# Attention and experts on one core: maximum rows written by GpSimd, 32 operand rows a head, three direct projections, and ten matmuls of constants at the start

### Which function is being tuned?

```python
D, H, E, K, DFF = 128, 16, 8, 2, 512        # x is (2, 256, 128), the context is (2, 512, 128), float32
def _mha(q_in, kv_in, in_w, in_b, out_w, out_b):
    ...
    scores = einsum('bhqd,bhkd->bhqk', q, k) / sqrt(dh)          # dh = 8
    out = einsum('bhqk,bhkd->bhqd', softmax(scores), v)
    ...
q = _ln(x, sa_ln_g, sa_ln_b)
x = x + _mha(q, q, sa_in_w, sa_in_b, sa_out_w, sa_out_b)
qc, kv = _ln(x, ca_q_ln_g, ca_q_ln_b), _ln(ctx, ca_kv_ln_g, ca_kv_ln_b)
x = x + _mha(qc, kv, ca_in_w, ca_in_b, ca_out_w, ca_out_b)
h = _ln(x, moe_ln_g, moe_ln_b)
vals, idx = top_k(h @ router_w.T + router_b, 2)
x = x + (softmax(vals) * fc2(gelu(fc1(h))) of the two chosen experts).sum()
```

### What was edited?

- A head takes 32 operand rows, at row 32 j: the first 8 of them are free and the other 24 hold its parts. Rows 0 to 7 take the maxima of all four heads; in the copy of head j, rows 2 j and 2 j + 1 are kept by a mask of `col` and the others are zero.
- GpSimd writes the rows of maxima with `tensor_scalar` on 8 partitions, two heads a step, and zeroes them with `memset`; the 48 DMAs of maxima and the 4 of zeros are gone.
- Three projections (`DIRECT`: keys and queries of batch 0, groups 0 and 1 of self-attention, and queries of batch 0, groups 0 and 1 of cross-attention) are split by VectorE alone from PSUM, and their queries are written straight into `q_op` in four strips; their 16 DMAs are gone.
- Ten matmuls of a tile of ones are issued before the first transpose.
- Every engine's list has a new order; among others, the first cross pass 1 stands before the last self pass 2, `cut_w1` moves behind the self units, and `times_v` comes in pairs.

```diff
-ROWS = 3 * DH
+STRIP = 32
+MAX_ROWS = 8
+START_UP = 10
+DIRECT = (("cq", 0, 0), ("sk", 0, 0), ("sq", 0, 0),)
 # set_q, SyncE
-                at = slice(2 + ROWS * j, 2 + ROWS * (j + 1))
+                at = slice(STRIP * j + MAX_ROWS, STRIP * (j + 1))
 # SyncE
-            def set_max_rows(u, j):
-                _, _, groups = UNITS[u]
-                q, _ = operands(u)
-                wait_read(sp, ("m", u))
-                sp.dma_start(q[0:2, groups[0]:groups[-1] + 1, j, :].bitcast(F32),
-                             negmaxT[2 * j:2 * j + 2, u % 2, 0:L * len(groups)].rearrange("r (g c) -> r g c", c=L).bitcast(F32)
-                             ).then_inc(max_rows[u % 2][j], 16)
 # GpSimd
+            def zero_max_rows(b, i):
+                pool.wait_ge(s2_full, 16 * (b + 1))
+                nc.gpsimd.memset(q_op[0:MAX_ROWS, b, 2 * i:2 * i + 2, :, :].rearrange("p g j c -> p (g j c)").bitcast(F32), 0.0
+                                 ).then_inc(q_zero[b], 1)
+            def set_max_rows(u, k):
+                a, b, groups = UNITS[u]
+                gi, two = k // 2, 2 * (k % 2)
+                wait_read(pool, ("m", u))
+                if a:
+                    pool.wait_ge(q_zero[b], groups[0] // 2 + 1)
+                else:
+                    pool.wait_ge(wiped[b], groups[gi] + 1)
+                if a and k == 0 and ("cq", b, groups[0] // 2) in DIRECT:
+                    wait_read(pool, ("cq", b, groups[0] // 2))
+                for j in range(two, two + 2):
+                    nc.gpsimd.tensor_scalar(q_op[0:MAX_ROWS, b, groups[gi], j, :],
+                                            negmaxT[:, u % 2, L * gi:L * (gi + 1)].bitcast(F32),
+                                            col[0:MAX_ROWS, MAX_ROW + j:MAX_ROW + j + 1], 1.0, ALU.mult, ALU.mult
+                                            ).then_inc(max_rows, 1)
+            nc.gpsimd.tensor_scalar(w1_hi[:, 0], mhalf[:, 0:1].unsqueeze(2).broadcast_to([128, NC1, D]), -2.0, 1.0, ALU.mult, ALU.mult
+                                    ).then_inc(start_up_ready, 1)
-            add_self_bias(); first_parts("sq", 0, 0); norm_context(0); first_parts("sk", 0, 0); first_parts("sq", 0, 1)
-            first_parts("sk", 0, 1); norm_context(1); first_parts("sq", 1, 0); first_parts("sk", 1, 0)
+            add_self_bias(); power("c", 0); norm_context(0, 0); norm_context(0, 1); power("c", 1); norm_context(1, 0)
+            first_parts("sq", 0, 1); norm_context(1, 1); first_parts("sk", 0, 1); first_parts("ck", 0, 2)
...
+            set_max_rows(3, 2); set_max_rows(3, 3); first_parts("cq", 0, 1); zero_max_rows(1, 0); zero_max_rows(1, 1)
+            cut_w1(0); set_max_rows(4, 0); set_max_rows(4, 1); cut_w1(1); cut_w1(2); power("y", 1); add_cross_bias(1)
 # VectorE
+            def split_direct(kind, b, i, gi):
+                item, g, at = (kind, b, i), 2 * i + gi, slice(L * gi, L * (gi + 1))
+                which, mask, _, _ = split_parts(item)
+                m = misc[:, bank(item), at]
+                bias = BIAS + G * which + g
+                wait_full(dve, item)
+                link(nc.vector.tensor_scalar(own_part[:, :], m, col[:, bias:bias + 1], col[:, mask:mask + 1], ALU.add, ALU.mult))
+                if kind == "sk":
+                    last = nc.vector.scalar_tensor_tensor(k_self[:, b, g, :], m, col[:, bias:bias + 1],
+                                                          own_part[:, :].bitcast(F32), ALU.add, ALU.subtract)
...
+                for j in range(4):
+                    strip = slice(STRIP * j, STRIP * (j + 1))
+                    last = nc.vector.scalar_tensor_tensor(q_op[strip, b, g, j, :], misc[strip, bank(item), at],
+                                                          col[strip, bias:bias + 1], own_part[strip, :].bitcast(F32),
+                                                          ALU.add, ALU.subtract)
...
-            norm_latents(0); norm_latents(1); context_stats(0); split("sq", 0, 0); context_stats(1); split("sk", 0, 0)
-            split("sq", 0, 1); split("sk", 0, 1); maxima(0); maxima(1); maxima(2); split("sq", 1, 0); maxima(3); maxima(4)
+            norm_latents(0); norm_latents(1); split_direct("sk", 0, 0, 0); context_stats(0); split_direct("sq", 0, 0, 0)
+            split_direct("sk", 0, 0, 1); context_stats(1); split_direct("sq", 0, 0, 1); maxima(0); maxima(1); maxima(2)
+            split("sq", 0, 1); maxima(3); maxima(4); split("sk", 0, 1); maxima(5); maxima(6); maxima(7); split("ck", 0, 2)
 # TensorE
+            pe.wait_ge(start_up_ready, 1)
+            for n in range(START_UP):
+                mm(s1[:, 0, :], w1_hi[:, 0, 0, :], w1_hi[:, 0].rearrange("p k c -> p (k c)"))
-            fill("xT", 0); fill("sq", 0, 0); fill("sk", 0, 0); fill("sq", 0, 1); fill("sk", 0, 1); fill("xT", 1)
-            fill("vs", 0); fill("sq", 1, 0); pass1(0); pass1(1); pass1(2); fill("sk", 1, 0); pass1(3); pass1(4); pass1(5)
+            fill("xT", 0); fill("sk", 0, 0); fill("sq", 0, 0); pass1(0); pass1(1); pass1(2); fill("sq", 0, 1); fill("cT", 0)
...
+            pass2(24); fill("cq", 0, 1); pass2(25); pass2(26); times_v(10); times_v(11); pass2(27); pass1(32); pass2(28)
+            pass1(33); pass1(34); times_v(12); times_v(13); pass2(29); pass2(30); pass1(35); pass1(36); pass2(31); pass1(37)
```

More of the change, by code:

```diff
@@ L25 @@
 W1_STAGE = 2
-(SA_G, SA_B, CQ_G, CQ_B, CKV_G, CKV_B, MOE_G, MOE_B, SA_BV, CA_BV, LO_Q, LO_K) = range(12)
-BIAS = 12
+START_UP = 10
+(SA_G, SA_B, CQ_G, CQ_B, CKV_G, CKV_B, MOE_G, MOE_B, SA_BV, CA_BV, LO_Q, LO_K, MAX_ROW) = range(13)
+BIAS = MAX_ROW + 4
 FC1_B = BIAS + 4 * G
@@ L161, in xattn_moe @@
         negmax_ready = sem("negmax_ready")
-        max_rows = [[sem(f"max_rows{k}{j}") for j in range(4)] for k in range(2)]
+        max_rows = sem("max_rows")
+        strips = {n: sem(f"strips_{n[0]}{n[1]}{n[2]}") for n in DIRECT}
         s2_full, probs_ready = sem("s2_full"), sem("probs_ready")
@@ L191, in wait_split, with wait_max_rows @@
         def wait_split(eng, item):
-            eng.wait_ge(split_ready, SPLITS[item] + 1)
-        def wait_max_rows(eng, u, j):
-            eng.wait_ge(max_rows[u % 2][j], 16 * (u // 2 + 1))
+            if item in DIRECT:
+                wait_read(eng, item)
+            else:
+                eng.wait_ge(split_ready, SPLITS[item] + 1)
+        def wait_max_rows(eng, u, heads):
+            eng.wait_ge(max_rows, sum(4 * len(groups) for _, _, groups in UNITS[:u]) + heads)
         def split_parts(item):
@@ L264, in _ @@
[L264 to L268, removed]
@@ L290, in power, with norm_context @@
                 nc.gpsimd.tensor_tensor(rstd[:, n, 0:w], veps[:, n, 0:w], mhalf[:, 0:w], ALU.pow).then_inc(rstd_ready, 1)
-            def norm_context(b):
+            def norm_context(b, half):
                 n = NORMS[("c", b)]
-                power("c", b)
                 pool.wait_ge(rstd_ready, n + 1)
-                for t in range(4):
+                for t in range(2 * half, 2 * half + 2):
                     c = c_sb[:, 4 * b + t, :]
@@ L398, in take @@
                     if u >= 2:
-                        for j in range(4):
-                            wait_max_rows(act, u - 2, j)
+                        wait_max_rows(act, u - 2, 4 * len(UNITS[u - 2][2]))
                     nc.scalar.copy(negmaxT[:, u % 2, 0:n], m[0:8, 0:n]).then_inc(free, 1)
@@ L444, in _ @@
             act.wait_ge(ld_id, 16)
[L445 to L452, removed]
-            evacuate(1); exponentials(17); exponentials(18); take("ck", 1, 3); exponentials(19); exponentials(20)
@@ L474, in _ @@
-            take("gT", 1); gelus(21); gelus(22); gelus(23); gelus(24); gelus(25); gelus(26); gelus(27); gelus(28); gelus(29)
-            gelus(30); gelus(31)
+            wipe(0, 0); wipe(0, 1); wipe(0, 2); wipe(0, 3); take("xT", 0); wipe(1, 0); wipe(1, 1); wipe(1, 2); wipe(1, 3)
+            take("sq", 0, 1); take("cT", 0); take("sk", 0, 1); take("ck", 0, 2); take("cv", 0); take("xT", 1)
+            take("ck", 0, 1); take("sq", 1, 0); take("sq", 1, 1); take("m", 0); take("sk", 1, 0); take("vs", 1)
@@ new lines, in _ @@
+            exponentials(0); take("ck", 0, 3); exponentials(1); exponentials(2); take("vs", 0); take("sk", 1, 1)
+            exponentials(3); take("ck", 0, 0); take("m", 1); exponentials(4); exponentials(5); take("cT", 1)
+            exponentials(6); exponentials(7); exponentials(8); exponentials(9); evacuate(0); exponentials(10)
+            exponentials(11); take("ck", 1, 0); exponentials(12); exponentials(13); exponentials(14); exponentials(15)
+            take("ck", 1, 3); evacuate(1); take("m", 2); take("cv", 1); take("aT", 0, 0); exponentials(16); take("ck", 1, 1)
@@ new lines, in _ @@
+            exponentials(17); exponentials(18); exponentials(19); take("m", 3); exponentials(20); take("ck", 1, 2)
+            exponentials(21); take("yT", 0); exponentials(22); exponentials(23); exponentials(24); exponentials(25)
```

(101 more changed lines are left out.)

164 lines of the change are left out of this document (70 added, 94 removed).

### What did one profiled run look like?

One profiled execution on the slowest core, in us unless ns is written; L12 is line 12 of the kernel. 1 busy time (PEld: TensorE's weight loads), 2 busy tenths in 40 slices (PEclk: granted clock), 3 DMA queues, 4 the chain that ended last, 5 costly groups with the idle time before them and its releaser, 6 DMA issues.

```text
span 205.8 us, 3702 instructions
## 1 busy us (share of the span) xinstructions
PE 181.6 (88%) x1272; PEld 124.5 (61%) x1272; DVE 113.9 (55%) x281; ACT 123.8 (60%) x251; POOL 48.4 (24%) x68
## 2 busy tenths in 40 slices
PE   0297569999999958899989999999999999999994
PEld 0174357657364525345544445444599999999993
DVE  2283598999443158999849888433205243503212
ACT  4975306688879730055965776879863454955350
POOL 2199921259668530011200000010000010000000
PEclk9999978999999997999999999999999999999999
DMA  5911110134951001000011000000000000000000
GB/s 100 311 56 38 38 34 6 34 116 151 321 192 69 10 29 48 1 0 5 10 35 38 5 2 1 4 1 0 5 0 0 3 0 3 0 25 5 0 0 25
DMA packets 8282, 8.86 MB, mean 43 GB/s; under 512 B 1408, under 2 KB 5576, under 8 KB 8264
## 3 DMA queue, kind: packets, MB, share of 16 engines
q1 hardware_dynamic: 7560, 8.27, 13.0%
q10 hardware_dynamic: 704, 0.36, 0.7%
HBM read 6.60 MB, written 0.26 MB: 33 GB/s over the span
## 4 chain that ended last, share of the span: by engine, by line
PE 62%; POOL 9%; DMA 7%; DVE 6%; ACT 6%; SPq 5%; issue 3%; ACTq 1%; DVEq 0%
PE s L655 36%; PE avp L655 16%; PE misc L655 7%; DMA w_sb<-w_dram 4%; DVE negmax L516 4%; POOL c_sb L298 3%; POOL part L308 3%; DMA q_op<-q_rows 2%; SPq L249 2%; ACT q_op L405 2%; SPq L231 1%; POOL w_lo L315 1%; PE misc L695 1%; ACT flat L352 1%; SPq L258 1%
## 5 line engine op out<-in xcount | busy, mean ns | idle before, releaser
L516 DVE TENSOR_REDUCE negmax<-s 128x1 f32<-128x512 f32 (+1 forms) x96 | 60.9, 683 | 9.4 <-PE s L655 9.0
L413 ACT ACTIVATE probs<-s 128x512 f32<-128x512 f32 x96 | 54.0, 597 | 19.1 <-PE s L655 18.4
L423 ACT ACTIVATE probs<-s,col 128x256 f32<-128x256 f32 x64 | 25.6, 475 | 21.2 <-PE s L655 21.1
L655 PE MATMUL s<-k_cross,q_op 128*128 128x512 f32 x64 | 28.7, 472 | 2.3 <-DMA q_op<-q_rows 0.5
L290 POOL TENSOR_TENSOR rstd<-veps,mhalf 128x2 f32<-128x2 f32 (+1 forms) x8 | 6.3, 789 | 90.2 <-DVE veps L495 90.1
L655 PE MATMUL s<-q_op,k_cross 128*128 128x512 f32 x64 | 26.0, 434 | 0.3 <-ACT probs L413 0.2
L352 ACT ACTIVATE flat<-misc,col 128x256 f32<-128x256 f32 (+1 forms) x32 | 15.6, 525 | 16.0 <-PE misc L655 14.5
L655 PEld LDWEIGHTS s<-k_cross,q_op 128*128 128x128 f32 x64 | 12.2, 197 | 15.3 <-issue 7.1
L308 POOL TENSOR_SCALAR part<-flat,col 128x512 fp32r<-128x512 f32 x20 | 15.6, 788 | 22.4 <-ACT flat L352 22.4
L655 PE MATMUL s<-wT_hi,w_hi 128*128 128x256 f32 x64 | 19.7, 307 | 0.4 <-issue 0.4
L655 PE MATMUL avp<-probs,v_cross 128*9 128x256 f32 x256 | 19.6, 381 | 0.0
(11 more groups left out here) (92 smaller groups left out, 245.8 us busy)
## 6 DMA issues: line engine op xcount, KB each, us to landing
w_sb<-w_dram SPq DMA_DIRECT2D x16, 256.0 KB, 3.5
q_op<-q_rows SPq DMA_DIRECT2D x32, 48.0 KB
pw<-proj_dram SPq DMA_DIRECT2D x4, 256.0 KB, 6.6
c_sb<-ctx_in_dram SPq DMA_DIRECT2D x2, 256.0 KB, 8.2
q_op<-negmaxT SPq DMA_DIRECT2D x32, 2.0 KB
aw<-attn_w_dram SPq DMA_DIRECT2D x1, 256.0 KB, 8.1
q_op<-negmaxT SPq DMA_DIRECT2D x16, 4.0 KB
out_dram<-x SPq DMA_DIRECT2D x2, 128.0 KB, 1.8
```

The source lines that it names most:

```text
L413: nc.scalar.activation(probs[:, n % NP_TILES, :], s2[:, n % S2_BANKS, :], ACT.Exp, scale=SCALE).then_inc(probs_ready, 1)
L423: last = nc.scalar.activation(probs[:, 2 * (n % 3) + cp, L * q:L * (q + 1)], fc1_ring[f % 4][:, L * q:L * (q + 1)], ACT.Gelu, bias=c(FC1_B ...
L516: nc.vector.tensor_reduce(dst, scores, AXX, ALU.max, negate=True).then_inc(s1_read, 1)
L655: return nc.tensor.matmul(dst, lhsT, rhs, start=start, stop=stop)
```

### What were the times without the change?

| | |
|---|---|
| time, median of 3 runs | 208.47 us (207.74 to 209.35) |
| profiled execution | 207.61 us, span 205.8 us |
| PE (TensorE matmul) | 181.6 us busy, 88% of the span |
| PEld (weight load) | 124.5 us, 61% |
| DVE (VectorE) | 113.9 us, 55% |
| ACT (ScalarE) | 123.8 us, 60% |
| POOL (GpSimd) | 48.4 us, 24% |
| chain that ended last | PE 62%, POOL 9%, DMA 7%, DVE 6%, ACT 6%, SyncE's queue 5%, issue 3% |

### What was expected?

TensorE was taken as the limit over most of the span, with gains only where it idles: 208.5 - 4 (start) - 5 (passage to cross-attention) = 199.5 us, range 194.5 to 205.5.

### Faster or slower?

Run time went down by 6.1%.

The changed kernel took 196.46 us (median of 4 runs, 194.97 to 198.62), the kernel before 208.91 us beside it (median of 4). The ratio is 0.9388, 95% interval 0.9306 to 0.947: 6.1% faster. Now and then an execution of the same kernel comes out slower, and the ratios leave such runs out (here the one of 198.62 us; the other three have a median of 195.86 us) while the medians keep them. The profiled execution took 197.05 us, span 195.3 us; that of the kernel before took 207.61 us, so the two traces differ by 10.6 us where the medians differ by 12.5.

What follows compares the result with a forecast made beforehand.

Steps and rivals of the forecast that it cites:

- the start: First two 16 us windows: with GpSimd out of the first query and key pair, 4 of TensorE's 14.3 us idle come back.
- the passage to cross-attention: Between self and cross pass 2: early cross scores return about 4 us of TensorE idle, plus 1 us for clock and waits.
- the rest: Remaining span: TensorE already full with the same matmuls, so no gain; GpSimd's new rows fit in its idle time.
- First scores: At the start: first scores near 16.5 us instead of 19.43 us, a first maxima tile little earlier.
- The warm clock: At the start: TensorE's clock is warmed beforehand; no separate size given.
- GpSimd's load: GpSimd's new rows: an estimated 25 us of small operations that fit in its idle time.
- The prediction's way to the slow side: Zeroing and GpSimd's rows queue behind masks and norms, delaying each unit's pass 2 by 1 us: 211.5 us; slower 0.08.

### Why was the prediction right, and where its steps were wrong?

The direction was right, and the time, 196.5 us against 199.5 predicted, lies in the range of 194.5 to 205.5. The prediction took 4 us from the start and 5 us from the passage to cross-attention, and nothing from the rest.

**The main cause.** The kernel is 12.5 us faster because the new order of the lists and the new means, maxima written by GpSimd and direct projections, work together; neither brings it alone. With the old order, maxima written by GpSimd and the expert weights split later, the kernel took 208.2 us, no better than before (ratio 1.0004). With the new order, its pairs of value products and its ten matmuls on top, but all projections masked by GpSimd and placed by DMA, it took 203.7 us, 4.5 us less. With the three direct projections it is the changed kernel, 196.5 us, 7.2 us less again. All the old means in the new order gave 217.8 us, slower than the kernel before. Single things taken out of the changed kernel cost much too: with maxima by DMA it took 215.1 us, with the pairs apart 202.9 us, with the early cross scores put back behind self-attention 200.6 us. The losses are not to be added up; each removes what the others stand on. How the direct projections would do in the old order was not tried.

**The start, 4 us predicted: right in size by luck, wrong in its reason.** The first self pass 2 (the second round of scores) came at 33.9 us and not at 37.6, 3.7 us earlier. The prediction put this down to the first query and key projections that bypass GpSimd. With those undone the first self pass 2 still came at 33.8 us. With the maxima by DMA it came at 36.7 us, after a wait of TensorE of 3.8 us, so 2.8 us of the 3.7 hang on the shorter way of the maxima; and that way pays only in the new order, for in the old one, with the expert weights split later, the first self pass 2 came at 37.2 us. First scores were guessed at 16.5 us and came at 17.8, from 19.4; VectorE waits for x of batch 1 first, and each direct query group takes four strips of 0.48 us. They came at 17.6 us with the masked projections too, and at 17.7 with all old means, so the new order moved them, in which GpSimd's norm of the context no longer stands between the first two masks, and not the bypass.

**The warm clock: next to nothing.** The prediction counted on the ten matmuls to warm TensorE's clock for the first projections, though with no term of its own. Without them the kernel took 196.7 us. They shorten the first eight projection records from 3.75 to 3.51 us, ahead of a wait of more than 5 us, and by one trace of each the first cross pass 2 came 0.8 us earlier with them and the span was 0.5 us shorter, which the times of the runs do not tell from noise.

**The passage to cross-attention, 5 us predicted: the mechanism held.** The time between the last self pass 2 and the first cross pass 2 fell from 19.0 to 7.6 us; the first cross pass 2 came 7.9 us earlier, of which 3.7 were won before, so about 4.2 net. Putting the early cross scores, which the new lists start before the last self pass 2, back behind it cost 4.1 us. What the prediction did not see is that this step hangs on the direct query projection: with it undone TensorE stood 3.7 us at the first cross score with self pass 2 queued behind it, and the kernel lost 7.2 us.

**The rest, 0 us predicted: this term was wrong.** "TensorE was already full and its matmuls are the same": full it was, and for that reason fewer changes between scores and value products show. The value products now stand in pairs, so TensorE goes over to them 23 times and not 47. The cross pass 2 took 54.4 us and not 57.3; with the pairs taken apart it took 57.2 us again. The 256 value products of cross-attention occupy 16.6 us and not 19.6:

```profile
L708 PE MATMUL avp<-probs,v_cross 128*9 128x256 f32 x256 | 16.6, 380 | 0.0
```

The timeline of the kernel before had this in it: two scores in a row start 0.22 to 0.24 us apart, but a score and the product behind it 0.32 us, and the first score behind a product and the next one 0.34 us. The term is 2.9 us in the cross stretch. By the traces the two steps before it brought 7.9 us where 9 were predicted, and with the 2.9 us and a loss of 0.3 behind them that makes 10.5 us of span. The medians differ by 12.5, and the 2 us between lie in the spread of the executions; no stretch can be named for them. That 196.5 lies only 3 us from 199.5 is thus in part luck: one term was missing and another was too high.

**GpSimd's load, estimated at 25 us and held to be free: too low, and free only by another edit.** The rows of maxima took 31.7 us and the four zeroings of rows 7.1:

```profile
L312 POOL TENSOR_SCALAR q_op<-negmaxT,col 8x256 fp32r<-8x256 f32 x64 | 31.7, 507 | 17.8 <-ACT negmaxT L415 17.8
```

With the expert weights still split during self-attention the maxima by GpSimd made the old order 10 us slower (218.3 us). Moving that split behind self-attention took the 10 us away. The prediction's way to the slow side, rows of maxima that queue behind GpSimd's masks, is therefore real in kind, but what was late were the masks: VectorE waited 15.3 us for those of the cross keys, which stood behind rows and weights. The change had moved 16 us of weight splitting out of their path.

### What carries over to other kernels?

When engines run fixed lists, a faster step and a new order are one change: the old order hides the faster step's gain, and the new order stalls on the old step. Test both by undoing one thing in the new kernel and by adding one thing to the old, for the two differ (pairs: 6.4 us lost when undone, 3 us lost when added). Before giving an engine new small steps, count its busy time in the stretch where they fall, and see what else of its work can wait. Where TensorE is full, look at the starts between matmuls of different shape, not only at their durations, and stand like with like.

### What did the runs show of the hardware?

- Going from full-array scores to the 9-column value products and back cost TensorE about 0.3 us for each entry, seen in the starts (0.32 and 0.34 us at the two edges against 0.22 to 0.24, and 0.55 us for 8 products against 0.98 for 16) and in time (6.4 us for 21 entries).
- On GpSimd a `tensor_scalar` of 8 partitions by 256 took 0.47 us in the median, while one of 128 partitions by 512, 32 times the elements, took 0.70 us. A `memset` of 8 by 2048 took 1.8 us.
- A strip of 32 partitions by 256 from PSUM took VectorE 0.48 us, as much as all 128 partitions did for the keys (0.48 us). Four strips in a row took 2.02 us.
- The column of the granted clock is not to be trusted alone. From 17.5 to 24 us it reads 0.50 in the changed kernel and 1.00 in the run without the ten matmuls, yet both took the same 1.91 us for four projection records (1.03 us at 28.9 us in the changed kernel, where the column reads 1.00):

```profile
17.50:24.00 6.50, 5.51 (x17) 4.38 (x18) 6.20 (x19) 1.62 (x3) 5.45 (x8) 0.50 0.00 1
```

```profile
17.50:24.00 6.50, 5.52 (x17) 4.38 (x18) 6.20 (x19) 1.62 (x3) 5.47 (x8) 1.00 0.01 1
```

  The level is then read from the durations: TensorE ran at half rate, 1.2 GHz, in both, after more than 5 us without a matmul.
